# Two expert layers: weights kept in SBUF, slot tables laid out value by value, bf16 count totals, one-hot tables in quarters

### Which function is being tuned?

```python
def _L0_ffn_ref(x, Wg, W1, W2, W3):          # b, t, c = 4, 1024, 128; e = 8; H = 256
    n = b * t
    capacity = max(1, int(CAPACITY_FACTOR * n / e))
    x_flat = x.reshape(n, c)
    scores = (x_flat @ Wg.T).T
    top_vals, token_idx = jax.lax.top_k(scores, capacity)
    token_w = jax.nn.softmax(top_vals, axis=-1)
    xg = x_flat[token_idx]
    h = jax.nn.silu(jnp.einsum('eic,ehc->eih', xg, W1)) * jnp.einsum('eic,ehc->eih', xg, W3)
    y = jnp.einsum('eih,ech->eic', h, W2) * token_w[..., None]
    out = jnp.zeros_like(x_flat).at[token_idx.reshape(-1)].add(y.reshape(-1, c))
    return out.reshape(b, t, c)

x = L0_attn_a_x
x = x + _L0_attn_a_ref(_layernorm(x, axis=-1), ...)      # causal attention, 16 heads of 8
x = x + _L0_ffn_ref(_layernorm(x, axis=-1), Wg, W1, W2, W3)
x = x + _L0_attn_b_ref(_layernorm(x, axis=-1), ...)      # attention over channels
x = x + _L0_ffn_ref(_layernorm(x, axis=-1), Wg, W1, W2, W3)
return x
```

### What was edited?

Five parts, all in the expert layers. (1) The raw weights of all 8 experts are loaded as soon as the causal attention has done its last product, into its probability buffers, and turned in 16 pieces of three transposes, one piece ahead of each count total; ScalarE writes them to SBUF buffers that no longer hold anything, where both layers read them. The DRAM copy and all loads of it go. (2) The counts of the 17 rounds whose total decides a digit are written in bf16 and summed by a bf16 matmul. (3) `mask4` and `VV` are laid out with the tokens innermost, and VectorE computes all of VV; each slot matmul reads its 20 values 512 bytes apart instead of side by side. (4) A one-hot table set signals after each quarter, and the indices of expert 0 are computed after the first quarter of expert 1's set. (5) TensorE's loop over pairs of experts is unrolled.

```diff
...
-    raw = [over_a(f"ka{h}", [6, P]) for h in range(2)]
-    wts = [over_a(f"ka{h}", [2, 3 * P]) for h in range(2)]
+    raw = [over_a(f"p{e // 2}", [6, P]) for e in range(E)]
...
+    countb = sb("countb", [P, 3], BF16)
+    sameb = sb("sameb", [P, P], BF16)
...
-    mask4 = sb("mask4", [P, 2 * P, 4], BF16)
-    VV = over_a("AO", [2 * P, 4, 5], BF16)
+    wts = [over_a(w, [2, 3 * P]) for w in ("split00", "split01", "split10", "split11", "vaug0", "vaug1", "V", "V")]
+    mask4 = sb("mask4", [P, 4, 2 * P], BF16)
+    VV = over_a("AO", [5, 4 * 2 * P], BF16)
-    lst = [sb(f"lst{h}", [P, 4, 5]) for h in range(2)]
+    lst = [sb(f"lst{h}", [P, 5, 4]) for h in range(2)]
...
-    wp_dram = nc.dram_tensor("wp_dram", [E, P, 6 * P], FP32).ap()
...
             pairs_of_groups(sp, group)
+            sp.wait_ge(pv_ok, NU * NG)
+            for e in range(E):
+                sp.dma_start(raw[e][:, 0:2, :], W1[e].rearrange("(a p) c -> p a c", p=P)).then_inc(raw_in, 16)
+                sp.dma_start(raw[e][:, 2:4, :], W3[e].rearrange("(a p) c -> p a c", p=P)).then_inc(raw_in, 16)
+                sp.dma_start(raw[e][:, 4:6, :], W2[e].rearrange("c (a g) -> c a g", g=P)).then_inc(raw_in, 16)
+
...
-                if l == 0:
-                    def prepare(i):
-                        reached(sp, prep_ps, i * 2)
-                        for h in range(2):
-                            e = bass.ds(i * 2 + h, 1)
-                            sp.dma_start(raw[h][:, 0:2, :], W1[e].rearrange("o (a p) c -> p (o a) c", p=P)).then_inc(raw_in[h], 16)
-                            sp.dma_start(raw[h][:, 2:4, :], W3[e].rearrange("o (a p) c -> p (o a) c", p=P)).then_inc(raw_in[h], 16)
-                            sp.dma_start(raw[h][:, 4:6, :], W2[e].rearrange("o c (a g) -> c (o a) g", g=P)).then_inc(raw_in[h], 16)
-                        for h in range(2):
-                            sp.wait_ge(prep_sb, i * 2 + h + 1)
-                            sp.dma_start(wp_dram[bass.ds(i * 2 + h, 1)].rearrange("o p n -> (o p) n"),
-                                         wts[h][:].rearrange("p a n -> p (a n)")).then_inc(wp_st[h], 16)
-
-                    prepare(0)
-                    with sp.Fori(1, E // 2) as i:
-                        prepare(i)
-                    for h in range(2):
-                        sp.wait_ge(wp_st[h], 16 * E // 2)
-
-                def load_w(e, h, used):
-                    reached(sp, f.y_ps, f.y_ps_0 + used)
-                    sp.dma_start(wts[h][:].rearrange("p a n -> p (a n)"),
-                                 wp_dram[bass.ds(e, 1)].rearrange("o p n -> (o p) n")).then_inc(f.w_in[h], 16)
-
-                load_w(0, 0, 0)
-                load_w(1, 1, 0)
-                with sp.Fori(1, E // 2) as i:
-                    load_w(i * 2, 0, i * 2 - 1)
-                    load_w(i * 2 + 1, 1, i * 2)
                 sp.wait_ge(f.scat, f.scat_0 + 64 * E)
                 if l == 0:
...
 
             link(keep(same[:], [[-16, E], [0, NCH]], 0, 1))
             link(keep(same[:], [[16, E], [0, NCH]], 15, -1))
+            gp.tensor_copy(sameb[:], same[:])
...
@@ -635,11 +615,6 @@
                 f = fs[l]
                 windows(f)
 
-                gp.wait_ge(f.place_ok, f.place_ok_0 + 1)
-                gp.tensor_scalar(VV[:, :, :, 0], mask4[:], iota_p[:], None, ALU.mult)
-                gp.tensor_tensor(VV[:, :, :, 1], mask4[:],
-                                 iota_tok[:].rearrange("p h c -> p (h c)").rearrange("p (c a) -> p c a", a=1).broadcast_to([P, 2 * P, 4]),
-                                 ALU.mult).then_inc(f.vv_gp, 1)
                 gp.wait_ge(f.acc_in, f.acc_in_0 + 64)
...
@@ -888,7 +863,7 @@
                     t = thr[:].bitcast(FP32)
                     for j in range(3):
                         ins = dve.tensor_scalar(over[:, j, :], sc[:], t[:, j:j + 1], 0.0, ALU.is_ge, ALU.add,
-                                                accum_out=count[:, j:j + 1])
+                                                accum_out=countb[:, j:j + 1])
                     ins.then_inc(f.cnt_ok, 1)
 
                 totals = ps[:, 6, 0:3]
@@ -960,41 +935,47 @@
                                          ALU.add).then_inc(f.turned_ok, 1)
                 dve.wait_ge(f.turned_ps, f.turned_ps_0 + 1)
                 link(dve.tensor_copy(place[:].rearrange("p a n -> p (a n)"), ps[:, 0, :]))
-                dve.tensor_tensor(mask4[:], place[:, 2:4, :].rearrange("p a n -> p (a n)").rearrange("p (n o) -> p n o", o=1).broadcast_to([P, 2 * P, 4]),
-                                  iota_blk[:].rearrange("p (o k) -> p o k", o=1).broadcast_to([P, 2 * P, 4]),
-                                  ALU.is_equal).then_inc(f.place_ok, 1)
+                blk = place[:, 2:4, :].rearrange("p a n -> p (a n)")
+                for k in range(4):
+                    ins = dve.tensor_scalar(mask4[:, k, :], blk, float(k), None, ALU.is_equal)
+                ins.then_inc(f.place_ok, 1)
+                flat4 = mask4[:].rearrange("p a n -> p (a n)")
                 w = ps[:, 1, 0:2 * P]
                 link(dve.tensor_copy(wpart[:, 0, :], w))
                 link(dve.tensor_tensor(wrest[:], w, wpart[:, 0, :], ALU.subtract))
                 link(dve.tensor_copy(wpart[:, 1, :], wrest[:]))
                 link(dve.tensor_tensor(wpart[:, 2, :], wrest[:], wpart[:, 1, :], ALU.subtract))
-                for v in range(3):
-                    ins = dve.tensor_tensor(VV[:, :, :, 2 + v], mask4[:],
-                                            wpart[:, v, :].rearrange("p (n o) -> p n o", o=1).broadcast_to([P, 2 * P, 4]), ALU.mult)
+                dve.wait_ge(f.place_ok, f.place_ok_0 + 1)
+                dve.tensor_scalar(VV[:, 0, :], flat4, iota_p[:], None, ALU.mult)
+                by_token = [iota_tok[:].rearrange("p h c -> p (h c)")] + [wpart[:, v, :] for v in range(3)]
+                for v in range(4):
+                    ins = dve.tensor_tensor(VV[:, 1 + v, :].rearrange("p (a n) -> p a n", a=4), mask4[:],
+                                            by_token[v].rearrange("p (o n) -> p o n", o=1).broadcast_to([P, 4, 2 * P]), ALU.mult)
                 ins.then_inc(f.vv_dve, 1)
 
-                def one_hot(e, h, used):
-
-                    reached(dve, f.lst_ps, f.lst_ps_0 + used)
-                    for half in range(2):
-                        for c in range(NCH):
-                            at = place[:, half, bass.ds(e * NCH + c, 1)]
-                            ins = dve.tensor_scalar(hot[h][:, half * NCH + c, :], iota_lo[:], at, None, ALU.is_equal)
+                def one_hot(e, h, used, quarters=range(4)):
+
+                    if quarters[0] == 0:
+                        reached(dve, f.lst_ps, f.lst_ps_0 + used)
+                    for q in quarters:
+                        for k in range(8 * q, 8 * q + 8):
+                            at = place[:, k // NCH, bass.ds(e * NCH + k % NCH, 1)]
+                            ins = dve.tensor_scalar(hot[h][:, k, :], iota_lo[:], at, None, ALU.is_equal)
                         ins.then_inc(f.hot_ok, 1)
 
                 def indices(e, h):
 
                     dve.wait_ge(f.lst_ps, f.lst_ps_0 + e + 1)
-                    dve.tensor_copy(lst[h][:].rearrange("p a v -> p (a v)"), ps[:, 5 + 2 * h, 0:20]).then_inc(f.lst_sb, 1)
+                    dve.tensor_copy(lst[h][:].rearrange("p v a -> p (v a)"), ps[:, 5 + 2 * h, 0:20]).then_inc(f.lst_sb, 1)
                     dve.wait_ge(f.lst_sb, f.lst_sb_0 + e + 1)
-                    dve.scalar_tensor_tensor(idx[h][:], lst[h][:, :, 1], float(P), lst[h][:, :, 0], ALU.mult,
+                    dve.scalar_tensor_tensor(idx[h][:], lst[h][:, 1, :], float(P), lst[h][:, 0, :], ALU.mult,
                                              ALU.add).then_inc(f.idx_ok, 1)
 
                 def weights(e, h):
 
                     reached(dve, f.y_sb, f.y_sb_0 + e - 1)
-                    link(dve.tensor_tensor(wsum[h][:], lst[h][:, :, 2], lst[h][:, :, 3], ALU.add))
-                    dve.tensor_tensor(wsel[h][:], wsum[h][:], lst[h][:, :, 4], ALU.add).then_inc(f.wsel_ok, 1)
+                    link(dve.tensor_tensor(wsum[h][:], lst[h][:, 2, :], lst[h][:, 3, :], ALU.add))
+                    dve.tensor_tensor(wsel[h][:], wsum[h][:], lst[h][:, 4, :], ALU.add).then_inc(f.wsel_ok, 1)
 
...
                 one_hot(0, 0, 0)
-                one_hot(1, 1, 0)
+                one_hot(1, 1, 0, (0,))
                 indices(0, 0)
+                one_hot(1, 1, 0, (1, 2, 3))
                 weights(0, 0)
                 indices(1, 1)
...
                 if l == 0:
-                    def prepare(i):
-                        for h in range(2):
-                            act.wait_ge(prep_ps, i * 2 + h + 1)
-                            reached(act, wp_st[h], i * 16)
-                            act.activation(wts[h][:], ps[:, 2 * h:2 * h + 2, 0:3 * P], ACT.Copy).then_inc(prep_sb, 1)
-
-                    prepare(0)
```

(104 more changed lines are left out.)

### Where does the old version spend its time?

The page is one execution under the profiler, slowest core; times in us unless marked ns, Lnnn a source line. Parts: engine busy times, 40 slices in busy tenths (PEclk is TensorE's granted clock), DMA queues, the critical chain, the costliest instruction groups (busy, mean ns, idle before and its releaser), DMA issues.

```text
span 1255.5 us, 20226 instructions
## 1 busy us (share of the span) xinstructions
PE 839.5 (67%) x5594; PEld 453.6 (36%) x5658; DVE 793.4 (63%) x2340; ACT 444.7 (35%) x678; POOL 361.8 (29%) x432
## 2 busy tenths in 40 slices
PE   6459777987779877798778865238744655215773
PEld 4224333333333333333333544115423543113542
DVE  6568666866668666686666357877405755786630
ACT  4505444544445444454446521002212322001221
POOL 6921111111111111111111310237874101033875
PEclk9759888988889888898889875559866767556886
DMA  5710111101111011110110054103433013001432
GB/s 134 162 34 10 28 27 28 20 7 27 26 27 21 6 27 26 27 20 7 27 26 1 1 159 151 50 18 79 78 34 71 1 43 116 0 0 38 79 67 27
DMA packets 60060, 54.26 MB, mean 43 GB/s; under 512 B 8506, under 2 KB 53572, under 8 KB 59204
## 3 DMA queue, kind: packets, MB, share of 16 engines
q1 hardware_dynamic: 48756, 45.38, 13.9%
q0 software_dynamic: 11264, 8.40, 4.8%
HBM read 30.94 MB, written 22.02 MB: 42 GB/s over the span
## 4 chain that ended last, share of the span: by engine, by line
PE 43%; DVE 18%; DMA 16%; issue 8%; POOL 7%; SPq 5%; ACT 3%; DVEq 0%; POOLq 0%; ACTq 0%
DMA ka<-k_dram 10%; PE ps L1364 10%; PE ps L1317 9%; PE ps L1349 7%; DVE blockmax L779 4%; PE ps L1320 2%; DVE over L890 2%; POOL out_dram L660 2%; POOL acc_dram L660 2%; SPq L423 2%; DVE AO L972 2%; DVE qa L982 2%; POOL probs L651 2%; PE ps L1541 1%; PE ps L1469 1%
## 5 line engine op out<-in xcount | busy, mean ns | idle before, releaser
L779 DVE TENSOR_REDUCE blockmax<-ps 128x4 f32<-128x512 f32 x576 | 376.8, 688 | 166.2 <-PE ps L1317 147.7
L1154 ACT ACTIVATE probs<-ps 128x1024 f32<-128x1024 f32 (+3 forms) x384 | 293.9, 808 | 333.9 <-PE ps L1349 333.3
L1317 PE MATMUL ps<-ka,qa 128*128 128x128 bf16 (+3 forms) x928 | 241.9, 314 | 24.4 <-DMA ka<-k_dram 12.0
L1349 PE MATMUL ps<-qa,ka 128*128 128x512 bf16 (+3 forms) x736 | 188.3, 337 | 83.2 <-DMA ka<-k_dram 77.3
L500 POOL TENSOR_SCALAR_AFFINE_SELECT probs<-probs 128x512 f32<-128x512 f32 x128 | 81.6, 637 | 543.3 <-ACT probs L1154 543.3
L1317 PEld LDWEIGHTS ps<-ka,qa 128*128 128x128 bf16 x960 | 96.8, 103 | 223.4 <-DVE blockmax L779 167.7
L1364 PE MATMUL ps<-probs,vaug 128*32 128x512 f32 (+3 forms) x1536 | 171.9, 521 | 2.9 <-POOL probs L500 2.8
L1320 PE MATMUL ps<-causal,identb 128*128 128x128 bf16 x512 | 115.8, 235 | 5.5 <-issue 4.6
L1349 PEld LDWEIGHTS ps<-qa,ka 128*128 128x128 bf16 x768 | 68.6, 102 | 113.5 <-issue 82.0
L982 DVE TENSOR_SCALAR qa<-iota_lo,place 128x128 bf16<-128x128 bf16 x512 | 86.1, 280 | 1.5 <-issue 1.3
L651 POOL DMA_INDIRECT probs<-xn_dram,idx x64 | 62.2, 972 | 59.4 <-DVE idx L990 41.1
(11 more groups left out here) (230 smaller groups left out, 1060.9 us busy)
## 6 DMA issues: line engine op xcount, KB each, us to landing
ka<-wp_dram SPq DMA_DIRECT2D x16, 384.0 KB, 3.2
xn_dram<-xn SPq DMA_DIRECT2D x16, 256.0 KB, 2.4
q_dram<-split SPq DMA_DIRECT2D x32, 96.0 KB, 1.8
k_dram<-split SPq DMA_DIRECT2D x32, 96.0 KB, 1.9
qa<-q_dram SPq DMA_DIRECT2D x16, 192.0 KB
ka<-k_dram SPq DMA_DIRECT2D x16, 192.0 KB
ka<-in_L_ffn_W_dram SPq DMA_DIRECT2D x24, 128.0 KB, 2.4
wp_dram<-ka SPq DMA_DIRECT2D x8, 384.0 KB, 2.4
```

The source lines that it names most:

```text
L779: dve.tensor_reduce(blockmax[c][:, 4 * n:4 * n + 4], bank.rearrange("p (k c) -> p k c", k=4), AX.X, ALU.max).then_inc(ring_free, 1)
L1154: act.activation(probs[t % NP][:, 2 * pr:2 * pr + 2, off:512], ps[:, 2 * pr:2 * pr + 2, off:512], ACT.Exp, scale=SCALE).then_inc(exp_ok, 1)
L1317: ins = pe.matmul(o, qa[par][:, c, j, (qb - 4 * c) * P:(qb - 4 * c + 1) * P], ka[par][:, j, kb * P:(kb + k) * P], start=True, stop=not diag)
L1349: ins = pe.matmul(ps[:, j, off:512], ka[g.par][:, j, kb * P:(kb + 1) * P], qa[g.par][:, c, j, off:512], start=True, stop=True)
```

### How fast was the old version?

| | before |
|---|---|
| median of 3 runs | 1261.12 us (1260.35 to 1262.14) |
| span of the profiled execution | 1255.5 us |
| PE busy (share of the span) | 839.5 us (67%) |
| DVE busy | 793.4 us (63%) |
| ACT busy | 444.7 us (35%) |
| POOL busy | 361.8 us (29%) |
| the chain that ended last | PE 43%, DVE 18%, DMA 16%, issue 8%, POOL 7%, SPq 5%, ACT 3% |

### What was expected?

Bound by a serial chain: count, total, next threshold, VectorE's table building, first gather. Savings of 2 x (5.4 + 6.5 + 3.8) = 31.4 us gave 1230 us, 1218 to 1242 in 8 of 10 cases.

### Faster or slower?

Run time went down by 3.3%.

| | before | after |
|---|---|---|
| median | 1261.07 us (1260.35 to 1262.14, 4 runs) | 1219.97 us (1219.39 to 1221.98, 4 runs) |
| ratio after / before | | 0.9673, 95% interval 0.966 to 0.9687 |
| span of the profiled execution | 1255.5 us | 1217.6 us |

The kernel is 41.1 us faster. In every run the time is about 2 us more than the span of the same execution; so the first trace of before (1255.5 us) is of an execution some 3.5 us faster than the median one.

A forecast was written before the change was run, and what follows sets the result against it.

The forecast's parts named there:

- The chain to the first gather: Expert layers, from count totals through VectorE's table building to the first gather: most of a gain there reaches the end.
- Tables: VectorE's building of VV: three strided products of 11.0 us become 4.5 to 7 us in all, saving 6.5 us each layer.
- GpSimd's share: GpSimd's part of building table VV: hidden beside VectorE's work; no saving of its own was counted.
- Count totals: Search rounds: fp32 total of 0.60 us becomes about 0.28 in bf16, 0.32 off 17 rounds, 5.4 us each layer.
- Early indices: One-hot tables: first index after about 6.8 us instead of 10.6, gathers and scatters follow, 3.8 us each layer.
- Turning the weights: Weight turning during the search: hidden and stays so; dropped loads free a little DMA time, put at nothing.
- Slower slot matmuls: Slot matmuls, values 512 bytes apart: 38 ns becomes 180, 48 us on the path, 1278 us; slower overall given 0.05.

### Why was the prediction right in its range and 10 us short in its sum?

**The main cause** of the 41.1 us is that three serial stages of each expert layer became shorter and everything behind them began earlier: the tables mask4 and VV took 5.8 us in place of 14.6 (8.8 us a layer), the search 41 us in place of 47.7 (6.7 us), and the time from the first one-hot table to the first transposes of gathered tokens 14.4 us in place of 18.3 (3.9 us). That is 38.9 us of the 41.2 us between two traces whose difference equals the measured gain; the other 2.3 us lie in stages that the change did not shorten, and these differ as much between two traces of the kernel before. With only the count totals put back to fp32 the kernel took 1233.9 us, 13.9 more than with the full change; with only the early indices taken back, 1229.2 us, 9.3 more; with only the old table layout put back, made by VectorE alone, 1241.3 us, 21.4 more. The prediction's terms for the three stages were 6.5, 5.4 and 3.8 us a layer, 31.4 us in both: two savings put too small and one of the right size make 7.5 of its 10 us short.

**The chain to the first gather.** The prediction said that savings there reach the end. Right: GpSimd needs 90 us from its first to its last scatter in every kernel traced (89.8 to 90.1), and starts when the chain lets it.

**Tables: mis-sized, the largest miss.** The table VV is five products with the mask of ranks. The prediction took each product at between half of and the full 1.23 us of the old mask, 4.5 to 7 us in all, and a saving of 6.5 us a layer. The stage became 8.8 us shorter. Mask and products take 3.4 us from start to start: 0.60 for each two-input product (0.68 as recorded), 0.40 for the scalar one and 0.55 for the four compares. The Trainium skill, "VectorE: DVE Perf Modes", section "What auto-detection actually checks", says that a two-input operation takes its double-rate mode if every tensor is 16-bit with step 1 or -1. The trace agrees: 1024 values took 1.23 us in the old mask, where an input repeats a value innermost, and 0.68 us in the new layout. The other part of what the old layout cost is the write into every fifth value: such a product took 3.08 us with GpSimd idle.

**GpSimd's share: wrong.** The prediction called it hidden beside VectorE's. It was not free: the one product that started while GpSimd's two-input product ran took 5.46 us before, against 3.08 with GpSimd idle; in the new layout with GpSimd's two values put back it took 2.60 against 0.68. The Trainium skill, "GPSIMD Engine Reference", section "8. Key points", says that the two engines share SBUF interfaces and contend when a VectorE instruction has two SBUF inputs. The traces agree for GpSimd's two-input product; beside its one-input operation a VectorE product took 3.0 us before and 0.68 in the new layout, no longer than alone. The part is small: the kernel with GpSimd's two values put back took 1221.3 us, with a table stage 1.1 to 1.2 us longer in each layer.

**Count totals: mis-sized.** The prediction took an fp32 total of 0.60 us out of each search round and put in a bf16 one, whose weight load of 105 ns and matmul of 180 ns it added to 0.28 us: 0.32 us a round. The records overlap almost wholly, the total takes 0.19 us, and a round is 0.39 us shorter: 6.7 us a layer in place of 5.4.

**Early indices: right.** Computing the first expert's indices after a quarter of the second expert's one-hot tables, and not after all of them, was to bring the first gather 3.8 us forward in each layer. Measured 3.9, and taking it back alone lengthened the same stretch by 4.0 and 3.9 us.

**Turning the weights: right as a number, wrong in its reason.** The prediction put keeping the turned weights on the chip at nothing, since turning them was hidden behind the search and would stay so. With weights handled as before and all else changed, the kernel took 1226.0 us, 6 us more than with the full change: the loop of load, six transposes, copy and store takes 8.2 to 8.6 us beside every three search rounds. Three rounds of before took 8.3 us in that layer, about as long, but three new ones take 6.9. The search of the first layer was then 44.5 us in place of 40.9. So the move saved nothing that the trace of before shows, and it is what lets 3.6 us or more of the shorter totals count. Counting those in full and this part at nothing came out only because both were changed together.

**Slower slot matmuls: did not happen.** The prediction's way to a slower kernel, 1278 us, was 180 ns for each matmul of a one-hot table with 20 table values 512 bytes apart. Thirty-two of them in a row take 1.35 us, 42 ns each, against 0.95 us with the values side by side and constant addresses, and 2.1 us in the loop of before, all at a granted clock of 1.00. The Trainium skill, "SBUF — State Buffer", section "Door 1: The DMA port swizzle", says that each access that moves on to a new 16-byte line pays a penalty. The 12 ns more for each matmul agree with it in direction. The stretch from the first one-hot table to the first transposes took 14.2 to 14.5 us in either layout, so none of it showed there.

**Open:** why the kernel with the weights as before lies 6.0 us above the full change in the medians and 3.4 us in the traces, and the one with the early indices taken back 9.3 and 7.2 us. Both traces are of the kernel's fastest execution, and jobs differ by up to 2 us.

### What carries over to other kernels?

Lay out a table that VectorE builds so that each write is side by side in memory and no input repeats a value innermost, and let TensorE read it with the large step: with VectorE alone on the table, that took its stage from 16.3 to 5.8 us, for 0.4 us more per 32 matmuls, which did not show in the time. When a serial loop gets shorter, look again at what was hidden behind it, since work that fitted 2.68 us rounds did not fit 2.29. Work given to GpSimd has to pay for the VectorE operations that it slows: two of the five values put back there made the stage 1.2 us longer.

### What did the runs show of the hardware beyond that?

The same 32 slot matmuls take some 2.1 us in TensorE's loop, where a register gives their addresses (old layout 2.1 us, new layout 2.0 to 2.2), and 0.95 (old layout) or 1.35 us (new) with constant addresses. Here is the loop of before and the unrolled code after, from their timelines:

```profile
854.94 0.95 PE L1516 MATMUL ps<-AO,qa 128*128 128x20 bf16 x32
863.90 2.12 PE L1516 MATMUL ps<-AO,qa 128*128 x32
```

```profile
836.41 1.36 PE L1488 MATMUL ps<-AO,qa 128*128 128x20 bf16 x32
845.30 1.34 PE L1488 MATMUL ps<-AO,qa 128*128 128x20 bf16 x32
```

The first row of before is code ahead of the loop, the second is in it. All four rows are at a granted clock of 1.00. The shorter matmuls of the unrolled code bought nothing that shows: with TensorE's loop kept and the new layout, the scatters took the same 90 us. A cast that shares no tile with GpSimd's work, 128x256 from fp32 to bf16, took 0.53 us beside GpSimd's one-input operation, before and with GpSimd's two values put back, and 0.29 us after the change.
